# A spectral layer and a convolution block on 8 cores: the second prelu as one maximum, with its scattering copies split between ScalarE and VectorE

## The chip, the cores and the metric

The kernel runs on the 8 cores of one Trainium2 chip, four on each of its two dies. Every core computes two of the 16 images; no core waits for another. The metric is the device time in microseconds (us) of the slowest core, from the launch of the program to its end. The tensor engine is called TensorE or PE, its weight loads PEld; VectorE is DVE, ScalarE is ACT, GpSimd is POOL, and SP (SyncE) issues most transfers.

## The reference

Two layers stand behind each other. The first is spectral: a Hartley transform over the rows and columns of each image, of which 20x20 modes are kept, a 64x64 channel mix per mode, the transform back, a Gaussian blur over all four axes (images and channels too), and a mask that zeroes the image's middle columns.

```python
x_ht = dht_2d(x)
out_ht = out_ht.at[:, :, :M1, :M2].set(compl_mul2d(x_ht[:, :, :M1, :M2], w1))
y = dht_2d(out_ht) / (H * W)
y = gaussian_smoothing_4d(y)
return y * mask                     # mask = |fftfreq(W)| <= 0.25
```

The second layer is a residual block of two 3x3 convolutions with three batch normalizations and two prelus, whose slopes are one number per channel:

```python
out = _bn(x, bn0_g, bn0_b, bn0_m, bn0_v)
out = _conv3x3(out, w1)
out = _bn(out, bn1_g, bn1_b, bn1_m, bn1_v)
out = _prelu(out, prelu1_a)
out = _conv3x3(out, w2)
out = _bn(out, bn2_g, bn2_b, bn2_m, bn2_v)
out = out + x
out = _prelu(out, prelu2_a)         # where(v >= 0, v, a * v)
```

x is 16x64x128x128 in float32, and so is the output.

## The kernel before

**Stage 1, up to about 140 us.** 32 tiles of x, each of two channels, ten images (the two of the core and four neighbours on each side, for the blur over images) and 128x128 points, come in through a ring of five buffers. ScalarE rounds each to a high part, VectorE forms the rest as a low part (L686), and TensorE multiplies both with the transform's table.

**Stage 2, modes and mix, about 141 to 183 us.** TensorE makes the second transform (L965), ScalarE brings the modes to `hbuf`, VectorE and GpSimd form sums and differences of mirrored modes (`sums_of_mirrored`, L275 and L276), and TensorE mixes the channels in five double rows (L982). After each, ScalarE copies a part out (`diff`, L466) and VectorE adds mirrored parts into `mixed` (`add_mirrored`, L718; five calls of 12, 12, 12, 12 and 18 instructions). VectorE also works out the normalizations: `variances` (L641 to L644), `refine_root` (L649 to L652) and `coefficients` (L660 to L671), between its calls of `add_mirrored`. `scale_ready` lets GpSimd fold the scales into the convolutions' weights (`split_weights`, `w_split`). The smoothing over channels (L1003) waits for the fourth `add_mirrored`, its fourth piece for the fifth.

**Stage 3, inverse transform and first convolution of image 0, about 183 to 212 us**, on TensorE (L1027, L1059), with evacuations on ScalarE (`u_evac` L484 and L487, `u_split`, `z_evac`) and VectorE (`yr_evac` L760 and L762, `u_rest`).

**Stage 4, 18 steps, about 212 to 351 us.** The first convolution and the residual are kept as functions of the columns' modes; each image is worked off in 9 groups of four column pairs (G = 9, B = 2), and step n handles group n. Each engine has its own code for a step (`step`), written by hand, in order; semaphores tie them together. For TensorE step n is: products m1 and m2 of the second convolution (L1109 x12, `conv2` part 0), lifting of group n+4 (L1095), turning of group n+5 (L1071), then products m0 and m3 and the residual (L1109 x12, L1134 x5, `conv2` part 1), and in image 0 pieces of image 1's inverse transform and first convolution. Around it: ScalarE takes the negative part of the lifted group (L531), VectorE makes the first prelu (`prelu1`, L783) and one part of the column transform (L787), GpSimd the other three (L347, L349). ScalarE rounds them to `v_hi` (`hi`, L560 and every third time L562), VectorE forms `v_lo` (`lo`, L794, L796). After part 0 ScalarE copies m1 and m2 to `m12` (L571), GpSimd forms their sum and difference `pq` (L357, L358), and VectorE adds that to the accumulated bank: `sum2` (L814), which gives `y2`, the block's output ahead of the second prelu.

**The second prelu.** ScalarE makes `neg2` = relu(-y2) (`neg_sum`, L538), and VectorE writes neg2*(1-a)+y2 straight to the output buffer `obuf` (`columns`, L832): four instructions of 64 partitions x 256 elements for each group, one for each pair of image half and column parity, because a partition of y2 holds one channel of one column parity, and a partition of obuf one channel of one half of the rows. Written elements lie 512 bytes apart. In the group at the image's edge (g = 4) there are eight smaller ones. In VectorE's step these come after `prelu1` and ahead of `sum2`.

When a whole image's columns are out (`cols_out`), the middle columns are filled by copies (L546, L553, L907), and the image is stored by 8 transfers of 512 KB, of the second image four from SP's queue and four from ScalarE's. A counter lets SP's four go when the first half of the last group's columns is written.

## Time and profile before

| | |
|---|---|
| three runs, median (lowest to highest) | 367.96 us (367.92 to 368.95) |
| profiled execution, its own time | 367.96 us |
| its span on the slowest core (core 3) | 366.3 us |
| spans of the 8 cores | 364.3 to 366.3 us |
| PE, PEld, DVE, ACT, POOL busy | 302.4, 288.5, 282.1, 188.6, 108.5 us |
| mean granted TensorE clock of core 3 | 0.944 |

The span runs from the first instruction to the last. The rest of the execution's own time, 1.7 us, lies around it. A busy time is a sum over stages with different limits, so it does not tell what an engine is worth in one of them; that is read from stretches. A granted clock of 1.00 is TensorE's level of 2.4 GHz, 0.50 that of 1.2 GHz.

### The profile page before, as it was taken

What the parts mean: (1) busy time and instruction counts of PE and PEld (TensorE: products, weight loads), DVE (VectorE), ACT (ScalarE), POOL (GpSimd) and SP (SyncE); (2) the same over time, 40 slices, a digit from 0 to 9 for tenths busy, and PEclk for the clock granted to TensorE, in tenths of its full rate; (3) what the DMA queues carried; (4) which work ended last, traced back from release to release, by engine and by line L of the source; (5) the groups of instructions that cost most, each with busy time, mean ns of one, the idle gap of its engine ahead of it and who ended that gap; (6) DMA issues with size and microseconds to landing.
All of it is one profiled execution on the core that took longest, in us unless ns stands there. A gap on an engine that the chain in (4) does not pass through costs nothing.

```text
span 366.3 us, 6896 instructions; the slowest of 8 cores (364.3 to 366.3 us)
## 1 busy us (share of the span) xinstructions
PE 302.4 (83%) x2336; PEld 288.5 (79%) x2336; DVE 282.1 (77%) x401; ACT 188.6 (51%) x275; POOL 108.5 (30%) x115
## 2 busy tenths in 40 slices
PE   0899899989999999999789999997879969678200
PEld 0899899989999898999688799897769968678200
DVE  0678788877888791588851699999998999998930
ACT  2667677676767670011075777664554655443200
POOL 7000000000000000438600567455463674654300
PEclk9999999999999999999899999999998978969855
DMA  7999999999999999910000000000000029200068
GB/s 194 333 338 329 338 341 327 317 338 325 344 343 331 320 338 319 330 66 0 2 2 1 2 0 2 3 1 0 2 0 2 3 57 314 90 0 3 0 187 271
DMA packets 13402, 59.64 MB, mean 163 GB/s; under 512 B 1724, under 2 KB 2488, under 8 KB 12344
## 3 DMA queue, kind: packets, MB, share of 16 engines
q1 hardware_dynamic: 13048, 57.10, 47.6%
q10 hardware_dynamic: 320, 2.10, 1.7%
q8 instruction: 20, 0.33, 0.3%
q14 instruction: 14, 0.11, 0.1%
HBM read 50.80 MB, written 8.39 MB: 162 GB/s over the span
## 4 chain that ended last, share of the span: by engine, by line
DVE 30%; DMA 28%; PE 17%; issue 13%; ACT 4%; POOL 2%; SPq 1%; DVEq 1%; ACTq 0%; POOLq 0%
DMA ring<-in_x_dram 28%; DVE obuf L832 8%; DVE v_lo L794 5%; PE bank L1059 4%; PE bank L965 3%; DVE y L814 2%; DVE x_lo L686 2%; DVE mixed L718 2%; ACT x_hi L442 2%; PE bank L945 2%; DVE act_f L783 2%; DVE v_lo L796 1%; PE bank L1003 1%; PE bank L1109 1%; PE bank L1027 1%
## 5 line engine op out<-in xcount | busy, mean ns | idle before, releaser
L686 DVE TENSOR_TENSOR x_lo<-ring,x_hi 128x1280 fp32r<-128x1280 f32 x64 | 94.4, 1487 | 16.5 <-ACT x_hi L442 15.8
L442 ACT ACTIVATE x_hi<-ring 128x1280 fp32r<-128x1280 f32 x64 | 81.6, 1276 | 40.1 <-DMA ring<-in_x_dram 39.7
L945 PE MATMUL bank<-x_hi,fwd_split 128*80 128x256 f32 x640 | 85.4, 285 | 16.1 <-ACT x_hi L442 15.8
L945 PEld LDWEIGHTS bank<-x_hi,fwd_split 128*80 128x80 f32 x640 | 77.6, 151 | 19.7 <-issue 19.5
L832 DVE SCALAR_TENSOR_TENSOR obuf<-neg,coef,y 64x256 f32<-64x256 f32 (+2 forms) x80 | 63.8, 798 | 1.0
L1109 PE MATMUL bank<-v_hi,w_hi 128*128 128x256 f32 x144 | 44.3, 307 | 12.7 <-DVE v_lo L796 9.1
L951 PE MATMUL bank<-x_lo,fwd_split 128*80 128x256 f32 x320 | 44.4, 285 | 0.0
L275 POOL TENSOR_TENSOR xx<-hbuf 64x40 f32<-64x40 f32 (+1 forms) x8 | 2.5, 310 | 141.6 <-ACT hbuf L450 138.5
L1109 PE MATMUL bank<-v_lo,w_hi 128*128 128x256 f32 x144 | 41.8, 290 | 0.0
L1109 PE MATMUL bank<-v_hi,w_lo 128*128 128x256 f32 x144 | 41.7, 290 | 0.0
L1109 PEld LDWEIGHTS bank<-v_hi,w_hi 128*128 128x128 f32 x144 | 28.8, 200 | 14.3 <-issue 14.1
L951 PEld LDWEIGHTS bank<-x_lo,fwd_split 128*80 128x80 f32 x320 | 37.5, 149 | 0.0
L357 POOL TENSOR_TENSOR pq<-m 128x256 f32<-128x256 f32 x18 | 21.4, 1188 | 47.0 <-DVE y L814 41.1
L347 POOL TENSOR_TENSOR v_f<-act_f 128x512 f32<-128x512 f32 x18 | 22.4, 1246 | 36.2 <-DVE act_f L783 36.2
L1109 PEld LDWEIGHTS bank<-v_lo,w_hi 128*128 128x128 f32 x144 | 28.9, 201 | 0.3
L1109 PEld LDWEIGHTS bank<-v_hi,w_lo 128*128 128x128 f32 x144 | 28.7, 199 | 0.0
L794 DVE TENSOR_TENSOR v_lo<-v_f,v_hi 128x1024 fp32r<-128x1024 f32 x18 | 27.2, 1509 | 0.2 <-ACT v_hi L560 0.2
L538 ACT ACTIVATE neg<-y 128x512 f32<-128x512 f32 x18 | 11.4, 633 | 29.4 <-DVE y L814 29.4
L675 DVE COPY tbuf<-bank 128x160 f32<-128x160 f32 x32 | 14.4, 450 | 12.4 <-PE bank L926 12.4
L560 ACT ACTIVATE v_hi<-v_f 128x1024 fp32r<-128x1024 f32 x18 | 19.0, 1054 | 8.5 <-PE bank L1134 7.6
L982 PE MATMUL bank<-xx,ring 128*128 128x112 f32 x200 | 22.5, 275 | 0.0
L982 PEld LDWEIGHTS bank<-xx,ring 128*128 128x128 f32 x200 | 22.4, 192 | 0.0
(121 smaller groups left out, 504.9 us busy)
## 6 DMA issues: line engine op xcount, KB each, us to landing
ring<-in_x_dram SPq DMA_DIRECT2D x64, 640.0 KB, 16.8
ring<-in_wmix_dram SPq DMA_DIRECT2D x10, 640.0 KB, 18.6
out_dram<-obuf SPq DMA_DIRECT2D x12, 512.0 KB, 6.2
out_dram<-obuf ACTq DMA_DIRECT2D x4, 512.0 KB, 10.4
w_f<-in_wconv_dram SPq DMA_DIRECT2D x1, 768.0 KB
f_sb<-in_f2tab_dram SPq DMA_DIRECT2D x1, 487.0 KB, 18.8
prow_sb<-in_prow_dram SPq DMA_DIRECT2D x1, 256.0 KB, 17.5
fwd_sb<-in_fwd_dram SPq DMA_DIRECT2D x1, 220.0 KB, 3.0
```

What stands on the lines that cost most here:

```text
L347: pool.tensor_tensor(v[:, :, 0:4:3, :], a[:, :, 0:N].rearrange("p e (h s) -> p e s h", s=2), a[:, :, 2:2 + N].rearrange("p e (h s) -> p e ...
L357: pool.tensor_tensor(pq[:, :, 0], m12[:, :, 0], m12[:, :, 1], ALU.add)
L442: act.activation(x_hi[:, n % 2, part], ring[:, n % XR, part], ACT.Copy).then_inc(x_hi_ready, 1)
L560: last = act.activation(v_hi[:, at:at + 4], v_f[:, (G * b + j) % AR], ACT.Copy)
L686: dve.tensor_tensor(x_lo[:, n % 2, part], ring[:, n % XR, part], x_hi[:, n % 2, part].bitcast(F32), ALU.subtract).then_inc(x_lo_ready, 1)
L794: last = dve.tensor_tensor(v_lo[:, at:at + 4], v_f[:, n % AR], v_hi[:, at:at + 4].bitcast(F32), ALU.subtract)
L832: last = dve.scalar_tensor_tensor(dst.rearrange("p h e -> p e h"), sneg, C2[rows, :], spos, ALU.mult, ALU.add)
L945: pe.matmul(full, fwd_split[:, t, i * NF:i * NF + BF], x_hi[:, n % 2, i * XW:(i + 1) * XW], start=i + t == 0, stop=False)
L951: last = pe.matmul(full, fwd_split[:, 0, i * NF:i * NF + BF], x_lo[:, n % 2, i * XW:(i + 1) * XW], start=False, stop=i == BI - 1)
L982: last = pe.matmul(flat[:, at:at + MIX_WIDE], ring[:, n % XR, m * 128:(m + 1) * 128], xx[cut][:, x_at:x_at + MIX_WIDE], start=True, stop=True)
L1059: last = pe.matmul(bank[:, z_bank(b, n), 0:12 * NP], w[:, 2 * kh + t, :], v[:, 12 * k + t:12 * k + t + 12, :], start=m == 0, stop=m == len ...
L1109: last = pe.matmul(halves[m], w[:, 2 * m + t, :], v[:, at:at + 4, m, :], start=t == 0 and k == 0 and m == ms[0], stop=t == 1 and k == 2 an ...
```

## The change

1. **Second prelu.** `sum2` is followed by `final_sum`: y3 = max(a*y2, y2), one VectorE instruction of 128x512. That is the prelu for slopes up to 1. For slopes above 1 the channel is computed with its sign turned: the sign (+1 or -1) goes into the second convolution's weights, B2 and the residual `yr`, and is taken back when the result is scattered. `neg2` and its ScalarE instruction go.
2. **Scatter.** `columns` is now four copies for a group, with the sign as a factor, of the same shapes as before: three on ScalarE, one on VectorE. `cols_out` becomes two counters, one for each engine. The last group's half no longer has a count of its own, and SP's and ScalarE's last stores wait for both counters.
3. **Order.** VectorE's step n does `lo`, then `finish(n-1)` (`sum2`, `final_sum` and its one copy), then `prelu1`; the sum of a group comes one step after its products. ScalarE's step n has the three copies of group n-1 where `neg_sum` was, ahead of the middle copies (`fill_last`) and of `hi`.
4. **Coefficients.** pcol and prow are loaded ahead of f2tab and carry the slopes as a row; `variances` and the square root come ahead of the modes, `refine_root`, the new `signs` and `coefficients` between and behind the sums of mirrored modes, ahead of the first `add_mirrored`. Nine dependent instructions on single columns become three on three columns. GpSimd multiplies the row of the second convolution with the sign (one instruction more) and waits for `signs_ready`.
5. The 14 matmuls without a use, `keep_busy(BUSY_MIXED)` (L934, behind the mix), go. `yr_evac` multiplies with the sign instead of copying.

```diff
+SCATTERED_BY_ACT, SCATTERED_BY_DVE = ((0, 0), (0, 1), (1, 0)), ((1, 1),)
-BUSY_ROWS, BUSY_TURNED, BUSY_MIXED = 3, 3, 14
+BUSY_ROWS, BUSY_TURNED = 3, 3
...
+        def column_pieces(n, pieces):
+            b, g = n // G, n % G
+            e = 4 * g + 1
+            for e0, ne in [(e, 4)] if g != 4 else [(e, 1), (e + 2, 2)]:
+                w0 = 2 * e0 + 92 if e0 < EPAD else 2 * (e0 - EPAD - 1)
+                q = (e0 - e) * N
+                for half, par in pieces:
+                    src = y3[par * C:(par + 1) * C, n % 2, q:q + ne * N].rearrange(
+                        "p (e h) -> p e h", e=ne)[:, :, half * 64:half * 64 + 64]
+                    dst = obuf[half * C:(half + 1) * C, b, :, w0 + par:w0 + par + 2 * ne - 1:2]
+                    yield dst.rearrange("p h e -> p e h"), src, SIGN2[par * C:(par + 1) * C]
...
             pool.wait_ge(scale_ready, 1)
+            pool.wait_ge(signs_ready, 2)
...
             take_rows(NX - 1)
+            act.wait_ge(inv_ready, 1)
+            act.activation(root[:, :], inv[:, :], ACT.Sqrt).then_inc(root_ready, 1)
...
-            def neg_sum(n):
-                act.wait_ge(y2_ready, n + 1)
-                if n >= 2:
-                    act.wait_ge(cols_out, n - 1)
-                act.activation(neg2[:, n % 2], y2[:, n % 2], ACT.Relu, scale=-1.0).then_inc(neg2_ready, 1)
+            def columns(n):
+                act.wait_ge(y3_ready, n + 1)
+                for dst, src, sign in column_pieces(n, SCATTERED_BY_ACT):
+                    last = act.activation(dst, src, ACT.Copy, scale=sign)
+                last.then_inc(cols_out[0], 1)
...
-                if G * b + g > 0 and g + LA < more:
-                    neg_sum(G * b + g - 1)
+                if G * b + g > 0 and g >= 0:
+                    columns(G * b + g - 1)
...
+            def final_sum(b, g):
+                n = G * b + g
+                dve.wait_ge(y2_ready, n + 1)
+                if n >= 2:
+                    for written in cols_out:
+                        dve.wait_ge(written, n - 1)
+                dve.scalar_tensor_tensor(y3[:, n % 2], y2[:, n % 2], A2, y2[:, n % 2], ALU.mult, ALU.max).then_inc(y3_ready, 1)
...
             def step(b, g, more):
                 lifted = g + LA >= more
-                if 0 <= g + LO + lifted < more:
-                    lo(b, g + LO + lifted)
+                if g + LO >= 0 and not lifted:
+                    lo(b, g + LO)
+                if g > 0:
+                    finish(b, g - 1)
+                if lifted and g + LO + 1 < more:
+                    lo(b, g + LO + 1)
...
-            keep_busy(BUSY_MIXED)
             pe.wait_ge(consts_in, 16 * NC_CONST)
```

How the instructions stand. First VectorE in a step of the second image (step 11): `v_lo` is `lo`, `y<-pq,bank` is `sum2`, `obuf` the scatter. Before:

```order
L794 TENSOR_TENSOR v_lo<-v_f,v_hi 128x1024
L783 SCALAR_TENSOR_TENSOR act_f<-neg,coef,bank 128x4x128
L787 TENSOR_TENSOR v_f<-act_f 128x4x64
L832 SCALAR_TENSOR_TENSOR obuf<-neg,coef,y 64x4x64 x4
L814 TENSOR_TENSOR y<-pq,bank 128x4x2x64
```

And now:

```order
L821 TENSOR_TENSOR v_lo<-v_f,v_hi 128x1024
L841 TENSOR_TENSOR y<-pq,bank 128x4x2x64
L851 SCALAR_TENSOR_TENSOR y<-y,pcol_sb 128x512
L857 TENSOR_SCALAR obuf<-y,coef 64x4x64
L810 SCALAR_TENSOR_TENSOR act_f<-neg,coef,bank 128x4x128
L814 TENSOR_TENSOR v_f<-act_f 128x4x64
```

Three of the four scattering instructions are gone, the maximum (L851) is new, and the sum stands ahead of the first prelu, for the group one earlier.

ScalarE in the same step: `m` is the copy of m1 and m2, `neg<-bank` the lifted group's negative part, `obuf<-obuf` a middle copy, `v_hi` is `hi`. Before:

```order
L571 ACTIVATE m<-bank 128x512
L531 ACTIVATE neg<-bank 128x512
L522 ACTIVATE zt<-bank 126x512
L538 ACTIVATE neg<-y 128x512
L553 ACTIVATE obuf<-obuf 128x16x58
L560 ACTIVATE v_hi<-v_f 128x1024
```

And now:

```order
L592 ACTIVATE m<-bank 128x512
L551 ACTIVATE neg<-bank 128x512
L542 ACTIVATE zt<-bank 126x512
L557 ACTIVATE obuf<-y,coef 64x4x64 x3
L574 ACTIVATE obuf<-obuf 128x16x58
L581 ACTIVATE v_hi<-v_f 128x1024
```

One instruction on 128x512 became three on 64x256, between the turned group and `hi`.

## Rows read from the trace of the kernel before

**Rows 1.** Four stretches, core 3: length; busy PE, PEld, DVE, ACT, POOL; clock; DMA.

```profile
215.00:286.00 71.00, 64.02 (x474) 60.65 (x473) 67.76 (x88) 41.73 (x76) 38.79 (x37) 0.98 0.00 1
286.00:325.00 39.00, 29.15 (x209) 28.28 (x208) 38.12 (x46) 21.51 (x33) 23.48 (x21) 0.88 0.36 109
325.00:351.00 26.00, 15.18 (x105) 14.52 (x104) 24.32 (x37) 7.48 (x11) 9.29 (x10) 0.83 0.00 1
178.00:182.00 4.00, 3.56 (x18) 3.59 (x19) 3.69 (x21) 0.60 (x1) 2.21 (x3) 0.61 0.00 0
```

**Rows 2.** Chain that ended last, shares of the span by engine.

```profile
DVE 30%; DMA 28%; PE 17%; issue 13%; ACT 4%; POOL 2%; SPq 1%; DVEq 1%; ACTq 0%; POOLq 0%
```

**Rows 3.** Groups by line and shape, 205 to 367 us: count, busy us, mean ns.

```profile
L832 DVE SCALAR_TENSOR_TENSOR obuf<-neg,coef,y 64x256 f32<-64x256 f32 x64 | 55.9, 873 | 0.7
...
L794 DVE TENSOR_TENSOR v_lo<-v_f,v_hi 128x1024 fp32r<-128x1024 f32 x18 | 27.2, 1509 | 0.2 <-ACT v_hi L560 0.2
...
L783 DVE SCALAR_TENSOR_TENSOR act_f<-neg,coef,bank 128x512 f32<-128x512 f32 x17 | 12.5, 737 | 3.7 <-ACT neg L531 3.7
L814 DVE TENSOR_TENSOR y<-pq,bank 128x512 f32<-128x512 f32 x18 | 12.4, 687 | 1.4 <-PE bank L1134 0.8
L538 ACT ACTIVATE neg<-y 128x512 f32<-128x512 f32 x18 | 11.4, 633 | 29.4 <-DVE y L814 29.4
...
L796 DVE TENSOR_TENSOR v_lo<-v_f,v_hi 128x256 fp32r<-128x256 f32 x6 | 5.6, 931 | 0.0
...
L553 ACT ACTIVATE obuf<-obuf 128x928 f32<-128x928 f32 x4 | 3.9, 966 | 0.0
```

**Rows 4.** ScalarE in time: `m12` of steps 0, 2, 9 and 14.

```profile
214.86 0.58 ACT L571 ACTIVATE m<-bank 128x512 f32<-128x512 f32 x1
...
229.69 0.58 ACT L571 ACTIVATE m<-bank 128x512 f32<-128x512 f32 x1
...
286.24 0.58 ACT L571 ACTIVATE m<-bank 128x512 f32<-128x512 f32 x1
...
325.03 0.60 ACT L571 ACTIVATE m<-bank 128x512 f32<-128x512 f32 x1 [1.32 <-PE bank L1109]
```

**Rows 5.** Chain in order of time, TensorE's pieces: start, us, instructions.

```profile
197.95 1.37 PE bank L1059 x6
...
279.19 1.41 PE bank L1109 x12
280.60 0.44 PE bank L1086 x4
...
283.79 0.77 PE bank L1134 x5
```

**Rows 6.** Timeline: image 1's inverse transform, ScalarE's copies with strided writing, `hi`.

```profile
217.63 3.57 PE L1027 MATMUL bank<-ytab_sb,ring 128*128 128x136 f32 x30
...
187.10 1.15 ACT L484 ACTIVATE u<-bank,coef 128x238 f32<-128x238 f32 x2 [0.17 <-PE bank L1027]
...
213.38 1.06 ACT L560 ACTIVATE v_hi<-v_f 128x1024 fp32r<-128x1024 f32 x1 [0.56 <-POOL v_f L349]
```

**Rows 7.** Timeline 150 to 184 us: normalization, mix and smoothing.

```profile
165.34 1.59 DVE L660 TENSOR_TENSOR coef<-root,pcol_sb 128x1 f32<-128x1 f32 x1
...
173.00 0.47 ACT L466 ACTIVATE diff<-bank 64x80 f32<-64x80 f32 x2 [3.99 <-PE bank L982]
...
173.29 8.60 DVE L718 TENSOR_TENSOR mixed<-bank,diff 64x4 f32<-64x4 f32 x42
...
178.44 5.22 PE L1003 MATMUL bank<-cblur_sb,mixed 128*128 128x128 f32 x30 [2.29 <-DVE mixed L718]
```

**Rows 8.** Timeline, end: issue of the last stores.

```profile
350.25 4.68 SPq L286 DMA_DIRECT2D out_dram<-obuf  x4
351.59 5.17 ACTq L286 DMA_DIRECT2D out_dram<-obuf  x4
```

**Rows 9.** Timeline: GpSimd's `pq`, one of its two halves, of step 15.

```profile
333.63 0.74 POOL L357 TENSOR_TENSOR pq<-m 128x256 f32<-128x256 f32 x1 [1.07 <-DVE y L814]
```

More of the change, by code:

```diff
@@ L304, in _ @@
                 load(n)
+            for dst, src in ((pcol_sb[:, :], pcol), (prow_sb[:, :, :], prow)):
+                sp.dma_start(dst, src).then_inc(norm_in, 16)
             sp.dma_start(f2_sb[:, :], f2tab).then_inc(f2_in, 16)
@@ L699, in _ @@
                 last.then_inc(dve_sums, 1)
+                if cut == 0:
+                    refine_root()
+            signs()
+            coefficients()
             products = flat[:, 0:KH * MIX_ROW].rearrange("q (i n) -> q i n", i=KH)[:, :, 0:KH * MG].rearrange(
@@ L736, in add_mirrored @@
                 last.then_inc(mixed_ready, 1)
[L738 to L743 removed]
+            for k in range(KH // 2):
                 add_mirrored(k)
```

127 lines of the change are left out of this document (56 added, 71 removed).

## Prediction, made before the changed kernel ran

> **What bounds the kernel now.** I read the stretches first, because a mean over 366 us mixes stages, then the groups by line, then single steps in time. In the 18 steps of stage 4 VectorE is busy 67.8 of 71 us in image 0, 38.1 of 39 in the first steps of image 1 and 24.3 of 26 at the end [rows 1]; TensorE is busy 90%, then 75%, then 58%. The chain that ended last has VectorE at 30% [rows 2]. Its costliest group is the scatter L832: 55.9 us in 64 full-size instructions of 873 ns [rows 3], and nothing shares it. So the reader is to see one engine that is full, and a second one that is nearly full in image 0 and has room in image 1. That difference decides what the change is worth.
>
> The steps in time: `m12` of step 0 starts at 214.86, of step 2 at 229.69, of step 9 at 286.24, of step 14 at 325.03 [rows 4]: 14.83, 56.55 and 38.79 us. ScalarE's last stores start at 351.59 [rows 8], 26.56 us after step 14.
>
> **TensorE's own need.** A step of TensorE at full clock, with image 1's turning L1086 in it, runs from 279.19 to 283.79+0.77=284.56, 5.37 us; without the 0.44 of L1086 it is 4.93 [rows 5]. A piece of the first convolution is 1.37 (L1059 x6) [rows 5]. Steps 2 to 8 hold nine pieces and two turnings: 7x4.93+9x1.37+0.88=47.7 us, where 56.55 were taken. Steps 0 and 1 hold the inverse transform: two steps and 44 instructions at 3.57/30 [rows 6] are 15.1, where 14.83 were taken, so those two already stand at TensorE.
>
> **Image 0, steps 0 to 8.** VectorE loses four scatters (4x0.87=3.5 us for a step) and gets the maximum and one copy. Neither is in the trace. The maximum on 128x512: L814 of the same size is 0.69, half of L794 0.75; between 0.55 and 1.2, I take 0.65. The copy of 64x256: 0.3 to 0.87, nearest to L832 without its second source, 0.6. VectorE's step is then `lo` 1.51 and a third of 0.93 (L796), `sum2` 0.69, 0.65, 0.6, L783 0.74, L787 0.45: 4.95 us, under TensorE's 6.8 in the mean. TensorE takes over: 47.7 plus 1.1 for a stall here and there instead of 56.55. **-7.7 us.**
>
> **The scatter on ScalarE.** Three pieces of 64x256 replace one instruction of 0.63 (L538). What a piece costs depends on its writing, 512 bytes apart. The nearest row is L484: two instructions of 238 elements with a strided destination and a factor from memory take 1.15 together [rows 6], 0.70 for one and 0.45 from the first to the second. Contiguous, by L538 and L560 (1.06 for 1024, 0.63 for 512, so 0.84 ns for an element), a piece would be 0.42. I take 0.48 from one to the next, 1.45 for three; bounds 1.0 and 2.3 (0.75 each, no overlap). In image 0 ScalarE has 41.7 busy of 71 [rows 1], and the added 0.9 us a step fits under TensorE.
> The Trainium skill (ScalarE: Activation LUTs, What ACT_TABLE_LOAD costs) gives about 280 ns + 0.833 N for an instruction with a factor from memory, and 93 ns of overlap; by it a piece is 0.49 us and the next starts 0.40 behind, three are 1.2. The trace has 0.70 for 238 elements where the formula gives 0.48, so a strided destination costs more here; the sum goes by the trace. Against the change speaks its page VectorE: DVE Perf Modes (The TRN2 errata): work from SBUF pays a fixed price for each instruction, so one instruction cut in three small ones pays it three times. By the two rows on contiguous data that fixed part is about 0.2 us, 0.4 more a step, and it is inside what I take.
>
> **Image 1: a circle takes over.** The order of the code closes one: ScalarE's three copies of group n-1, then `hi(n+3)`; VectorE's step n+1 begins with `lo(n+3)`, which waits for it, then `sum2(n)`, `final_sum(n)`; ScalarE's copies of group n wait for that. Once round: 1.45 + `hi` 1.06 (a tenth more for every third's L562) + `lo` 1.51+0.3 + `sum2` 0.6 + maximum 0.62 (each starts some 0.08 before the end of the one ahead) + two hand-overs of 0.09 = 5.7 us. In image 0 that is under TensorE's 6.8 in the mean, in image 1 it is over TensorE's 4.93. The middle copies lie inside the circle, between the scatter and `hi`: two of 0.9 in step 10, one in each of steps 11 to 13 (L553 0.97 [rows 3]). Steps 9 to 13: 5.7 + 7.5 + 3x6.6 = 33.0 where 38.79 were taken. **-5.8 us.** Bounds from the unknown parts: circle 5.2 to 6.9, so -8 to 0.
>
> **From step 14 to the stores.** Now 26.56 us, with VectorE working off a backlog of scatters. After: TensorE's part 1 of step 14 (4.93-1.41-1.33 for L1095 and L1071 = 2.2), then three steps of 3.6 to the end of the last part 0 without its part 1: 2.2+1.4+2x3.6=10.9. `lo` of group 17 comes out of the last turn of the circle (scatter, middle copy, `hi`, `lo`) and holds step 16 by about 0.8. Then the last group alone: `m12` 0.6, `pq` 2x0.74 [rows 9], `sum2` 0.69, maximum 0.65, three copies 1.7: 5.1 and hand-overs of 0.5. 17.3 us plus 0.9 for the group at the image's edge, whose pieces are six on ScalarE: 18.2. **-8.4 us.**
>
> **Setup.** Before, the fifth `mixed` sum ends at 173.29+8.60=181.89, although the mix's last part is out at 173.47, because coefficients came between the second and the third (a single column took 1.59 in L660 beside GpSimd's work) [rows 7]. Now all that is done by 158 to 160: roots ahead of the modes while VectorE waits for them, signs and coefficients (4+5 short instructions and four on 128x2) behind the sums at 153. Added work there is about 1 us for `signs`, and the first two `mixed` sums start up to 2 us later than before; they catch up at the third, since the mix delivers only every 4.4 us (3.99 idle before each, [rows 7]). The fourth ends at about 171.5, the fifth, 18 of the 42 instructions at 0.205, at 173.5+3.6=177.1: 4.8 earlier. Smoothing starts at once behind the mix at 172.8 instead of 178.44. Its three pieces before the wait ran at a clock of 0.61 in 178 to 182 [rows 1], although the 14 idle matmuls stood before them; now only a wait of about 1.3 us is left, so I count 0.6 for that. **-5.4 us.** Bounds: -7 (no wait, full clock) and -2 (the clock falls at 176 and GpSimd's work, earlier by 7 us, slows the sums). The weights are ready by about 172, which nothing waits for before 186. pcol and prow ahead of f2tab: 263 KB before, 327 now, at most 2 us of transfer at the span's mean of 163 GB/s (the page); f2tab is needed only when the last x tile has been turned, at 141, so nothing. `yr_evac` with a factor instead of a copy reads the same PSUM: nothing.
>
> **Last stores.** Before, SP's four went 1.3 us ahead of ScalarE's [rows 8]. Now all eight wait for all columns. The transfers are bound by bytes behind that, so between 0 and +1.3: **+0.7.**
>
> **Sum.** -7.7-5.8-8.4-5.4+0.7 = -26.6: span 366.3 to 339.7. The execution's own time was 1.7 above its span and equal to the median of the three runs, 367.96; so 341.4, and with 0.6 for the clock, which in image 1 was already 0.88 and 0.83 [rows 1] and will have TensorE waiting 1 to 2 us a step again, **342 us**; its own range 337 to 347.
>
> **Rivals.**
> A. *The circle is slower.* ScalarE's pieces at 0.75 and the maximum and `lo` slowed by GpSimd, which shares time with VectorE (L794 is 1.51 in the mean, though many are 1.22): circle 6.9. Image 1 -0, end -7, image 0 -5.5 as its shorter steps (6.3) become 6.9: 348 to 350. For it: strided writing and the second source of the maximum. Against: VectorE's load falls by a third, so GpSimd meets it less.
> B. *The clock falls.* TensorE waits in each step of image 1; for 286 to 325 the clock was 0.88 [rows 1], that is a quarter of the time at the lower level. At 1.2 GHz a step of 4.93 takes up to 9.9, above the circle; half of image 1's steps so, by 3 us each, give 352 to 355. Against: TensorE is busier after the change (4.93 of 6.6 against 4.93 of 7.8).
> C. *TensorE alone bounds.* If `lo` and the scatter overlap more than I see (pieces at 0.35, `lo` at 1.22), image 1's steps come to 5.3 and the end to 16: 335 to 337.
> D. *The setup gain is lost* to GpSimd's weights beside the sums, the rest as forecast: 346.
> E. *Slower than before.* ScalarE's scattering is the place. If a piece costs p, a step takes about 4.25+3p. It meets the 8.1 us of a step now at p = 1.28 us, and with setup and end the whole is slower from about 1.45; at 1.5 it would be about 375. Against: that is three times the pace of L484 and above the 0.87 that L832 takes on VectorE with two sources and GpSimd beside it.
>
> **How the numbers follow.** Forecast 0.50, A 0.15, B 0.12, C 0.12, D 0.06, E 0.03; 0.02 for something else in which the gain is gone, at about 367. The time of the likeliest is 342. The range takes in C, A, D and the lower part of B: 335 to 352. Within 0.3% is what a measurement of this kernel can hardly tell from no change: 1.1 us. Faster 0.95, same 0.01, slower 0.04.
>
> **What would show it.** Right: VectorE under 80% in 215 to 280; `m12` steps of image 0 at 6.3 and 7.7; in image 1 `lo` waiting for `hi` or the scatter for `final_sum`; smoothing at about 173; last scatter at about 324. A piece on ScalarE over 0.6 from one to the next, or a clock under 0.8 in image 1, makes it wrong upward; VectorE still above 90% would say that the maximum and its copy cost far more than taken.

## The result, and the profile after

The changed kernel takes 367.6 us (median of 20 runs, 366.7 to 369.0); the kernel before, on the same chip, 368.9 (median of 19 runs). Executions in which the cores of one die ran at a lower granted clock than the others are left out of this median and of all those below. The ratio is 0.9965, its 95% interval 0.9953 to 0.9977: faster by a third of a per cent. The forecast was 342 us. The profiled execution of the changed kernel has a span of 366.5 us on its slowest core, core 0, and an own time of 368.05. The one of the kernel before was 0.9 us under its median and this one 0.5 over, so the two spans, 366.3 and 366.5, do not show the 1.3 us between the medians.

First the same stretches as in [rows 1]: the windows of the kernel after, in the same columns.

```profile
215.00:286.00 71.00, 64.05 (x460) 60.49 (x460) 53.43 (x69) 53.43 (x94) 33.18 (x34) 0.95 0.00 1
286.00:325.00 39.00, 27.73 (x203) 25.81 (x201) 28.34 (x33) 26.85 (x40) 22.00 (x22) 0.96 0.36 109
325.00:351.00 26.00, 14.45 (x88) 13.74 (x88) 13.95 (x20) 16.12 (x25) 7.04 (x8) 0.80 0.03 6
178.00:182.00 4.00, 3.67 (x32) 3.70 (x33) 1.43 (x3) 1.08 (x4) 3.07 (x3) 1.00 0.02 4
```

VectorE is now busy 53.4 of 71 us where it had 67.8: the load went away as the change says. But ScalarE has 53.4 too, TensorE the same 64 as before (90%), and in image 1 no engine is above 73%. VectorE is no longer full, nobody else has become so, and the time is the same: something makes the engines wait for one another. The waits of VectorE, ScalarE and TensorE (215 to 351 us; engine, line, releaser: total, times, longest) name it:

```profile
ACT obuf L557 <- DVE y L851: 32.8, 16, 3.4
...
DVE v_lo L821 <- ACT v_hi L581: 12.7, 8, 4.0
...
PE bank L1116 <- DVE act_f L810: 9.2, 6, 2.7
PE bank L1130 <- ACT m L592: 8.0, 5, 3.7
...
DVE v_lo L821 <- ACT v_hi L583: 5.2, 3, 2.5
```

ScalarE's scatter waits for VectorE's maximum 16 times, VectorE's `lo` waits for ScalarE's `hi` 11 times, where before it waited 0.2 us in all (L794 in [rows 3]), and TensorE waits for what stands behind either. That is the circle that the prediction expected for image 1 only. What its parts cost (groups with their shapes, 200 to 351 us):

```profile
L557 ACT ACTIVATE obuf<-y,coef 64x256 f32<-64x256 f32 x48 | 35.8, 746 | 28.9 <-DVE y L851 28.5
L821 DVE TENSOR_TENSOR v_lo<-v_f,v_hi 128x1024 fp32r<-128x1024 f32 x18 | 24.5, 1363 | 18.0 <-ACT v_hi L581 12.7 <-ACT v_hi L583 5.2
L851 DVE SCALAR_TENSOR_TENSOR y<-y,pcol_sb 128x512 f32<-128x512 f32 x18 | 19.8, 1102 | 4.4 <-DVE y L841 4.0 <-ACT obuf L557 0.2
L857 DVE TENSOR_SCALAR obuf<-y,coef 64x256 f32<-64x256 f32 x16 | 10.9, 683 | 1.7
```

And one clean turn of it in time, in image 0, ScalarE's rows and then VectorE's:

```profile
248.88 2.31 ACT L557 ACTIVATE obuf<-y,coef 64x256 f32<-64x256 f32 x3 [1.86 <-DVE y L851]
251.21 1.06 ACT L581 ACTIVATE v_hi<-v_f 128x1024 fp32r<-128x1024 f32 x1
...
255.72 0.82 ACT L557 ACTIVATE obuf<-y,coef 64x64 f32<-64x64 f32 x2 [1.36 <-DVE y L851]
```

```profile
252.37 1.23 DVE L821 TENSOR_TENSOR v_lo<-v_f,v_hi 128x1024 fp32r<-128x1024 f32 x1 [1.43 <-ACT v_hi L581]
253.51 0.68 DVE L841 TENSOR_TENSOR y<-pq,bank 128x512 f32<-128x512 f32 x1
254.44 1.19 DVE L851 SCALAR_TENSOR_TENSOR y<-y,pcol_sb 128x512 f32<-128x512 f32 x1 [0.24 <-DVE y L841]
```

From scatter to scatter 6.84 us: three pieces 2.33, `hi` 1.06, `lo` 1.14 to the next start, the sum with the wait of 0.24 behind it 0.93, the maximum 1.19, and hand-overs. Each row starts where the one before lets it. The prediction had this turn at 5.7.

The steps, read off `m12` (L592) of steps 0, 2, 9 and 14, which answer [rows 4], and the last stores, which answer [rows 8]:

```profile
210.53 0.58 ACT L592 ACTIVATE m<-bank 128x512 f32<-128x512 f32 x1
...
228.07 0.58 ACT L592 ACTIVATE m<-bank 128x512 f32<-128x512 f32 x1
...
284.50 0.58 ACT L592 ACTIVATE m<-bank 128x512 f32<-128x512 f32 x1
...
325.29 0.58 ACT L592 ACTIVATE m<-bank 128x512 f32<-128x512 f32 x1
...
349.62 5.59 SPq L302 DMA_DIRECT2D out_dram<-obuf  x4
349.63 6.47 ACTq L302 DMA_DIRECT2D out_dram<-obuf  x4
```

The balance in us, before, forecast, after:

| stretch | before | forecast | after |
|---|---|---|---|
| start to `m12` of step 0 | 214.86 | 209.5 | 210.53 |
| steps 0 to 8 | 71.38 | 63.6 | 73.97 |
| steps 9 to 13 | 38.79 | 33.0 | 40.79 |
| step 14 to the last stores | 26.56 | 18.2 | 24.34 |
| last stores to the end | 14.7 | 15.4 | 16.9 |

So 4.3 us were won ahead of stage 4, 2.4 were lost in it, and 2.2 behind it, each read on the slowest core. The other cores say how far such a reading carries. Steps 0 to 8 come in two lengths some 1.6 us apart: 69.9 us on seven cores and 71.4 on the one shown before, 72.3 to 72.6 on four cores and 74.0 on four after, so 2.4 to 2.6 were lost there like for like. Steps 9 to 13 and 14 to the stores agree within 0.4 us on all cores. From the last stores to the end, core by core, the change adds 0.5 to 1.7 us, 1.5 in the median, and not 2.2. The setup's rows, which answer [rows 7]:

```profile
155.07 0.16 DVE L687 TENSOR_TENSOR coef<-root,pcol_sb 128x3 f32<-128x3 f32 x1 [0.17 <-DVE prow_sb L672]
...
174.60 3.59 DVE L750 TENSOR_TENSOR mixed<-bank,diff 64x4 f32<-64x4 f32 x18 [2.00 <-ACT diff L486]
...
178.33 0.91 PE L1024 MATMUL bank<-cblur_sb,mixed 128*128 128x128 f32 x6 [1.71 <-DVE mixed L750]
```

Two of the three instructions L660 took 1.59 us, each beside an instruction of GpSimd; L687, in place of all three, takes 0.16 at 155, where GpSimd is idle, the fifth `mixed` sum is 18 instructions that end at 178.2 instead of 42 that end at 181.9, and TensorE's clock in 178 to 182 is 1.00 instead of 0.61.

### The profile page after: what moved, and what is told of

Same layout as the page of the kernel before. It is cut to its first block, busy times and chain, and to the rows that moved or that the text cites. A ratio compares the mean times of both kernels' runs of the same rounds, so it can differ in the third digit from the quotient of the medians.

```text
span 366.5 us, 6900 instructions; the slowest of 8 cores (360.8 to 366.5 us)
## 1 busy us (share of the span) xinstructions
PE 300.8 (82%) x2322; PEld 286.2 (78%) x2322; DVE 246.3 (67%) x356; ACT 217.3 (59%) x317; POOL 102.3 (28%) x116
## 4 chain that ended last, share of the span: by engine, by line
PE 27%; DMA 26%; DVE 15%; ACT 14%; issue 10%; POOL 2%; DVEq 1%; SPq 0%; ACTq 0%; POOLq 0%
DMA ring<-in_x_dram 26%; PE bank L1004 6%; ACT obuf L557 6%; PE bank L967 4%; PE bank L1080 4%; DVE y L851 4%; ACT v_hi L581 3%; DVE x_lo L713 3%; PE bank L1048 3%; PE bank L987 3%; DVE y L841 2%; DVE v_lo L821 2%; ACT x_hi L463 2%; PE bank L1130 2%; PE bank L973 2%
## 5 line engine op out<-in xcount | busy, mean ns | idle before, releaser
L713 DVE TENSOR_TENSOR x_lo<-ring,x_hi 128x1280 fp32r<-128x1280 f32 x64 | 94.6, 1488 | 18.3 <-ACT x_hi L463 17.5
L557 ACT ACTIVATE obuf<-y,coef 64x256 f32<-64x256 f32 (+2 forms) x60 | 41.4, 689 | 33.3 <-DVE y L851 32.8
L821 DVE TENSOR_TENSOR v_lo<-v_f,v_hi 128x1024 fp32r<-128x1024 f32 x18 | 24.5, 1363 | 18.0 <-ACT v_hi L581 12.7
L1116 PE MATMUL bank<-lift_sb,zt 126*128 126x128 f32 x144 | 20.5, 287 | 9.8 <-DVE act_f L810 9.8
L1116 PEld LDWEIGHTS bank<-lift_sb,zt 126*128 126x128 f32 x144 | 18.5, 199 | 11.5 <-issue 11.3
L374 POOL TENSOR_TENSOR pq<-m 128x256 f32<-128x256 f32 x18 | 13.6, 756 | 49.7 <-DVE y L841 42.4
L851 DVE SCALAR_TENSOR_TENSOR y<-y,pcol_sb 128x512 f32<-128x512 f32 x18 | 19.8, 1102 | 4.4 <-DVE y L841 4.0
## 6 DMA issues: line engine op xcount, KB each, us to landing
prow_sb<-in_prow_dram SPq DMA_DIRECT2D x1, 320.0 KB, 19.2
```

Source lines behind the costliest of these rows:

```text
L557: last = act.activation(dst, src, ACT.Copy, scale=sign)
L713: dve.tensor_tensor(x_lo[:, n % 2, part], ring[:, n % XR, part], x_hi[:, n % 2, part].bitcast(F32), ALU.subtract).then_inc(x_lo_ready, 1)
L821: last = dve.tensor_tensor(v_lo[:, at:at + 4], v_f[:, n % AR], v_hi[:, at:at + 4].bitcast(F32), ALU.subtract)
L851: dve.scalar_tensor_tensor(y3[:, n % 2], y2[:, n % 2], A2, y2[:, n % 2], ALU.mult, ALU.max).then_inc(y3_ready, 1)
L1116: last = pe.matmul(bank[:, Z1_BANK, q * N:(q + 1) * N], zt[:, q * 128:(q + 1) * 128], lift_sb[:, :], start=True, stop=True)
```

## Experiments

Every ratio is to the kernel before, measured alongside on the same chip, with its 95% interval. "The changed kernel" is the one of the diff above; where nothing is said, an experiment starts from it. The stretches of the profiled executions stand together in a table at the end of this section.

**1. `hi` ahead of the scatter.** ScalarE's scatter and middle copies move behind `hi` in the step:

```
-                if G * b + g > 0 and g >= 0:
-                    columns(G * b + g - 1)        # and the middle copies
                 if 0 <= g + HI < more:
...
                     hi(b, g + HI)
+                if G * b + g > 0 and g >= 0:
+                    columns(G * b + g - 1)        # and the middle copies
```

> ScalarE does hi of group n+3 ahead of the three scattering copies and the middle copies; nothing else differs from the changed kernel. Theory 1 (the circle: scatter on ScalarE, hi, lo, sum2, final_sum, scatter): the scatter leaves the circle, steps 9 to 13 fall from 40.8 us to about 30, steps 0 to 8 from 74 to about 66, total about 347 us. Theory 2 (no circle, the steps are long because ScalarE's copies at 0.75 us and the maximum at 1.19 us are added work, or because the clock falls): the order changes nothing, 366 to 369 us, and VectorE still waits for v_hi.

Measured: 352.9 us (352.2 to 353.8, 4 runs), ratio 0.955 [0.951, 0.958]. The same instructions in another order are 4.2% faster than the changed kernel. ScalarE's scatter then waits for the maximum 6.5 us instead of 32.8, and `lo` waits 1.0 us for `hi` instead of 17.9. What `hi` now waits for is TensorE:

```profile
ACT v_hi L581 <- PE bank L1155: 11.7, 8, 2.1
ACT obuf L557 <- DVE y L851: 6.5, 6, 1.9
```

The gain lies where image 1 is: steps 9 to 13 take 31.9 us instead of 40.8, the end 19.9 instead of 24.3. Steps 0 to 8 take 72.0 where 66 had been expected: there `hi` waits 9.6 of those 11.7 us, and the scatter stands behind it.

**2. The group before finished ahead of `lo`.** VectorE makes the sum, the maximum and its copy first, then `lo`; ScalarE is as in the changed kernel:

```
-                if g + LO >= 0 and not lifted:
-                    lo(b, g + LO)
                 if g > 0:
                     finish(b, g - 1)
+                if g + LO >= 0 and not lifted:
+                    lo(b, g + LO)
```

> VectorE's step does sum2, final_sum and its copy of group n-1 ahead of lo of group n+2; ScalarE is as in the changed kernel. Theory 1: the circle is cut at another place, since final_sum no longer stands behind a lo that waits for hi; about 350 us, steps 9 to 13 about 33 us. Theory 2: nothing, 366 to 369 us.

Measured: 352.7 us (352.3 to 354.1, 3 runs), ratio 0.953 [0.949, 0.958]. Another edge of the same circle, on another engine, is cut and 4% come back again, but not all from the same place. Steps 9 to 13 fall to 32.5 us, as with cut 1: that two cuts with nothing in common but the circle both take 8 to 9 us out of these five steps is what shows the circle in image 1. In steps 0 to 8 this cut takes 8.2 us out (65.8 instead of 74.0), cut 1 only 2.0; at the end cut 1 gains 4.4 and this one nothing (24.9). The window from step 2 to step 9, columns as in [rows 1]:

```profile
228.49:278.26 49.77, 47.84 (x347) 44.76 (x346) 43.33 (x55) 42.33 (x73) 27.17 (x29) 1.00 0.00 1
```

With this cut TensorE is busy 47.8 of 49.8 us at full clock, where the prediction had a need of 47.7 and a time of 48.8. Image 0 was held by the circle, and without it TensorE sets the pace as forecast.

**3. The setup part alone.** The kernel before, with the earlier roots and coefficients, the earlier load of `pcol` and `prow` and without the 14 idle matmuls; second prelu and scatter as before.

```
-            variances()
-            add_mirrored(0)
-            refine_root()
-            add_mirrored(1)
-            coefficients()
-            for k in range(2, KH // 2):
+            for k in range(KH // 2):
```

> The kernel before with only the setup part of the change: small tables loaded earlier, square root and coefficients ahead of the first mixed sum, coefficients together, the 14 idle matmuls gone; second prelu and scatter as before. If the setup is worth what its rows say (m12 of step 0 about 5 us earlier) and nothing later takes it back: 363 us, ratio 0.987. If the steps give it back (a wait later on absorbs it): 366 to 368 us.

Measured: 365.0 us (4 runs, 364.0 to 365.7), ratio 0.987 [0.984, 0.991]. The setup is worth 1.3%, 4.8 us of 369.7. The whole change is worth 0.35%, so the rest of it, prelu and scatter, costs about 0.9%, 3.5 us. The small difference between the kernels is two large effects that cancel.

**4. Two pieces on ScalarE, two on VectorE.**

```
-SCATTERED_BY_ACT, SCATTERED_BY_DVE = ((0, 0), (0, 1), (1, 0)), ((1, 1),)
+SCATTERED_BY_ACT, SCATTERED_BY_DVE = ((0, 0), (0, 1)), ((1, 0), (1, 1))
```

> The changed kernel with two scattering copies on ScalarE and two on VectorE. Theory 1: the circle loses one ScalarE piece of 0.76 us in about 17 turns, and VectorE has room: 13 us less at most, about 357 us, since TensorE's steps of 7.7 in image 0 are not shortened. Theory 2 (added work counts wherever it is, VectorE is the fuller engine): same or slower, 367 us or more.

Measured: 364.6 us, ratio 0.986 [0.983, 0.989], 1.0% or 3.8 us below the changed kernel, for 0.75 us less on ScalarE in each of 17 turns. The gain is smaller than 17x0.75 and smaller than the 10 us expected; the piece is now ahead of `act_f` and `lo` on VectorE, which may be why, and no run shows it. `lo` still waits 6.5 us for `hi`.

**5. GpSimd's products behind the maximum.**

```
-                    pool.wait_ge(y2_ready, g)
+                    pool.wait_ge(y3_ready, g)
```

> The changed kernel, but GpSimd's two products m*row function of group n+? (L374, L375) wait for the semaphore of the maximum of the group before instead of that of the sum y2, so they never start beside the maximum. In the changed kernel the maximum (128x512) takes 1.18 to 1.19 us wherever a product of GpSimd starts together with it and 0.75 where none does. Theory 1 (GpSimd's work beside it takes the time; the circle scatter, hi, lo, sum, maximum sets the steps): the maximum falls to 0.75 in nearly every step, the products start 0.75 to 1.0 us later, which nothing waits for in the middle steps; some of the 0.43 us a step is given back because the products then stand beside the VectorE instruction behind it (act_f or lo). Total 361 to 366 us where the changed kernel has 367.6, ratio to the kernel before 0.98 to 0.995. Rival (the maximum simply costs 1.19 on fresh data in SBUF): it stays 1.19 and the time stays at 367 to 368. Rival 2 (the products are on the path to the sum): the time rises by 0.3 to 0.5 us a step, 371 or more.

Measured: 364.0 us (363.6 to 364.6), ratio 0.985 [0.982, 0.988]. The two groups (columns as above):

```profile
L857 DVE TENSOR_SCALAR obuf<-y,coef 64x256 f32<-64x256 f32 x16 | 15.2, 951 | 1.7
...
L851 DVE SCALAR_TENSOR_TENSOR y<-y,pcol_sb 128x512 f32<-128x512 f32 x18 | 13.6, 758 | 4.4 <-DVE y L841 4.2
```

The maximum fell from 1102 to 758 ns in the mean and the copy behind it rose from 683 to 951: what GpSimd takes from VectorE is moved, not saved (with the smaller copies of the edge group the two have 32.6 us of VectorE in the changed kernel and 32.3 here). It still gains 1.15% or 4 us, since the maximum is in the circle and the copy is not. The Trainium skill (GPSIMD Engine Reference, Key points) says that GpSimd shares its SBUF interfaces with VectorE and that the contention is with instructions that run in a 2-port performance mode or have two SBUF inputs; the maximum has two, and this run agrees on it. The copy reads one tensor and a factor, and by these rows it is slowed too; in which mode it runs no row shows.

**6. Both cuts** (1 and 2 together).

> The two cuts of the circle together: ScalarE makes v_hi before it scatters the group before, and VectorE finishes the group before (sum, maximum, copy) before it makes v_lo. Theory 1 (one circle, and either cut opens it): the second cut finds nothing of the circle left; what remains is TensorE's need in image 0 and the busy time of VectorE and ScalarE in image 1, so the time stays within 2 us of the single cuts: 350 to 354 us, ratio 0.945 to 0.96. Rival (two separate delays, each worth 16 us): another 8 to 16 us less, 337 to 345. Rival 2 (the orders spoil each other, since v_lo now comes after the work on y and v is late for TensorE): 356 or more.

Measured: 348.7 us (348.2 to 349.1), ratio 0.943 [0.941, 0.945]: about 4 us below either cut alone, and below the 350 to 354 that theory 1 had. That either cut opens the circle wholly was wrong. From step 0 to step 14 the pair takes 98.5 us (up to 100.3 on other cores, with an end that much shorter) and cut 2 alone 98.3, where cut 1 has 103.9 and the changed kernel 114.8; so up to there cut 2 does it all, and cut 1 adds its gain at the end, 21.8 us for 24.9. The window from step 2 to step 9:

```profile
227.22:279.02 51.80, 49.20 (x357) 45.87 (x356) 44.36 (x57) 42.01 (x74) 27.00 (x28) 1.00 0.01 1
```

It is 2.0 us longer than with cut 2 alone, but it also holds ten more of TensorE's instructions: ScalarE copies `m12` of step 9, which ends the window, later against TensorE's work. From TensorE's first product of the second convolution to its last piece of image 1's first convolution it is 60.8 us here and 60.9 with cut 2 alone, 65.4 with cut 1, and 69.0 in the changed kernel.

**7. The middle copies of image 1 behind `hi`**, the scatter still ahead of it.

```
                 if G * b + g > 0 and g >= 0:
                     columns(G * b + g - 1)
-                if G * b + g == G * (B - 1) + 1:
-                    fill()                        # and fill_last
...
                     hi(b, g + HI)
+                if G * b + g == G * (B - 1) + 1:
+                    fill()                        # and fill_last
```

> The changed kernel, but ScalarE's middle copies of image 0 (two of 0.9 us in step 10, one in each of steps 11 to 14) stand behind hi instead of between the scatter and hi; the scatter stays ahead of hi. Theory 1 (what lies between scatter and hi is in the circle): image 1 from step 9 to the stores gets shorter by about 0.9 us for each of four to six copies, less what they then hold up behind hi (the evacuations of m and z, 0.9 later): 3 to 5 us, so 362.5 to 364.5 us, and nothing changes in image 0. Rival (image 1 is bound by something else, such as the busy time of ScalarE or the low clock): no change, 367 to 368.

Measured: 365.6 us (364.8 to 366.3), ratio 0.988 [0.986, 0.991]. Steps 0 to 8 take 73.9 as after; from step 9 to the stores 61.6 us instead of 65.1. One turn, with the copy (L574) now outside (timeline of ScalarE):

```profile
305.95 2.24 ACT L557 ACTIVATE obuf<-y,coef 64x256 f32<-64x256 f32 x3 [1.16 <-DVE y L851]
308.21 1.06 ACT L581 ACTIVATE v_hi<-v_f 128x1024 fp32r<-128x1024 f32 x1
309.18 0.96 ACT L574 ACTIVATE obuf<-obuf 128x928 f32<-128x928 f32 x1
...
312.72 2.30 ACT L557 ACTIVATE obuf<-y,coef 64x256 f32<-64x256 f32 x3 [1.12 <-DVE y L851]
```

6.77 us a turn; the same turn of the changed kernel goes from 304.92 to 312.53, 7.61. The difference is the copy's 0.9. By the ratios the kernel is 0.8% or 3.1 us below the changed one, at the lower edge of the 3 to 5 expected.

**8. What a piece costs.** The second piece reads the first one's partitions; the second half's pieces run in the other order of elements.

```
+                    if (half, par) == (0, 1):
+                        src = y3[0:C, ...]          # par 0 again
...
+                    elif half == 1:
+                        yield dst, src.rearrange("p e h -> p h e"), ...
```

> A look at what a piece of the scatter costs. The changed kernel, but (a) ScalarE's second piece reads the same 64 partitions as the first (and so copies the first again; the odd columns of the first half are then not the reference's), (b) the pieces of the second half (ScalarE's third and VectorE's one) run in the other order of elements: four neighbours 8 bytes apart in the inner loop and the rows 512 bytes apart in the outer one, instead of the rows inside. Theory 1 (an address step of 512 bytes in the inner loop costs time for each element on ScalarE): the third piece falls from 0.75 to 0.5 us or less, the second stays. Rival (changing the start partition keeps a piece from overlapping the one ahead): the second starts 0.2 to 0.3 us before the end of the first, and the third still lasts 0.75. Rival 2 (0.75 is what 256 elements from 64 partitions cost with a factor from memory, whatever the order): nothing changes. The total is within 3 us of 367.6 in the last case and 3 to 6 less in the first.

The total, 366.1 us in one run, says nothing at this size. In the trace, three pieces of one step in the changed kernel, and then of this one (in the second fence each row names the pieces from its own start on: all three, the last two, the last):

```profile
248.88 0.76 ACT L557 ACTIVATE obuf<-y,coef 64x256 f32<-64x256 f32 x1 [1.86 <-DVE y L851]
249.65 0.77 ACT L557 ACTIVATE obuf<-y,coef 64x256 f32<-64x256 f32 x1
250.43 0.76 ACT L557 ACTIVATE obuf<-y,coef 64x256 f32<-64x256 f32 x1
```

```profile
250.33 2.06 ACT L563 ACTIVATE obuf<-y,coef 64x256 f32<-64x256 f32 x3 [2.32 <-DVE y L857]
250.89 1.50 ACT L563 ACTIVATE obuf<-y,coef 64x256 f32<-64x256 f32 x2
251.63 0.76 ACT L563 ACTIVATE obuf<-y,coef 64x256 f32<-64x256 f32 x1
```

The second piece, now with source and destination on the same partitions as the first, starts 0.56 us behind it and not 0.77. The third has the other destination half, starts 0.74 behind the second, and lasts 0.76 in the other element order as well. So a piece lasts 0.75 us whatever the order, and the overlap of 0.2 is lost when the pieces change partitions. The rival on the start partition was right, theory 1 on the stride of the inner loop was not. Either change is enough by itself: in the changed kernel the second piece differs from the first in its source (and factor) alone, the destination stays, and it starts 0.77 behind; here the third differs from the second in its destination alone, and in its element order, and starts 0.74 behind. The Trainium skill (ScalarE: Activation LUTs, What ACT_TABLE_LOAD costs) gives 186 ns + 0.833 ns for each element, 93 ns more for a factor from memory, and an overlap of 93 ns. By that such an instruction is estimated at 0.49 us; the duration in the trace is half as much again, and of the overlap the changed kernel has none.

**9. The prediction's own prices.** Two pieces on ScalarE (1.5 us, where 1.45 had been taken for three), GpSimd's products behind the maximum (0.75; 0.65 had been taken). The third piece is left out.

```
+SCATTERED_BY_ACT, SCATTERED_BY_DVE = ((0, 0), (0, 1)), ((1, 1),)
+                    pool.wait_ge(y3_ready, g)
-                             obuf[t * C:(t + 1) * C, b, rows]...
+                             obuf[0:C, b, rows]...
```

> The changed kernel at the prices that the prediction had taken: ScalarE's third piece of the scatter is left out (the even columns of the second half of each image are not computed; the stores of the second half send the first half's rows, of the same size), so that two pieces take 1.5 us, near the 1.45 taken for three; and GpSimd's products wait for the maximum, so that it takes 0.75 instead of 1.19 (taken: 0.65). If the prediction failed by its prices alone, its sum comes back: steps 2 to 8 at TensorE's need, turns of 5.9 us in image 1, 342 to 345 us. If its structure failed too (image 0 was priced as TensorE's need, although ScalarE's split of u stands between scatter and hi there, and VectorE's rest of u ahead of lo, so that the circle is over TensorE's need in image 0 as well), image 0 stays at 70 us or more for steps 0 to 8 and only image 1 and the end get shorter: 354 to 359 us. The two orders with hi first or the sum first, which take image 0 down to about 66 with pieces of 0.75, speak for the second.

Measured: 362.2 us (361.3 to 363.1, 3 runs), ratio 0.979 [0.973, 0.984]. This number misleads by the end: all stores read the first 64 partitions, and the last ones then take longer.

```profile
338.36 6.92 ACTq L302 DMA_DIRECT2D out_dram<-obuf  x4
```

They start at 338.36, 11.3 us ahead of the changed kernel's, but the span ends 22.2 us later (360.6) and not 16.9. Read to the stores, stage 4 lasts 127.8 us where the changed kernel has 139.1 and the forecast had 114.8. So with the prices as taken 11.3 of the 24.3 us come back and 13.0 don't: prices and structure failed by about half each. Six of the eight cores are 1.6 us better still in steps 0 to 8 (67.2 us, not 68.8), which leaves the structure at least 3.6 us of its miss there.

**10. The end of image 1, with both cuts.** The last three groups are scattered two pieces on ScalarE and two on VectorE, each of the two queues of stores waits for its own half, and the last middle copy moves from step 14 to step 15.

```
+FILL_AT = 2, 3, 4, 6
+TAIL_BY_ACT, TAIL_BY_DVE, TAIL = ((0, 0), (0, 1)), ((1, 0), (1, 1)), 15
...
+            act.wait_ge(cols_out[0], TAIL)
+            act.wait_ge(cols_out[1], G * B)
```

> The kernel with both cuts of the circle, and the end of image 1 changed in three ways: the last three groups' pieces are two on ScalarE (first half of the rows) and two on VectorE (second half), SP's last stores of the first half wait for ScalarE's pieces and ScalarE's of the second half for VectorE's, and the last middle copy moves from step 14 to step 15. With both cuts, ScalarE's three pieces took 2.19 at the very end with VectorE idle behind its one of 0.44, and TensorE waited 2.06 us for the evacuation of m in step 15, which stood behind six pieces and a middle copy. Theory (in the end of image 1 the scatter on ScalarE stands in line ahead of m and of the stores): the last stores start 2.5 to 4 us earlier, 344.5 to 346.5 us, ratio to before 0.932 to 0.938. Rival (what ends last there is the clock and TensorE, and the stores are bound by bytes): 348 to 349 as with both cuts alone.

Measured: 346.1 us (345.9 to 349.3), ratio 0.937 [0.932, 0.942]. From step 14 to ScalarE's last stores 19.2 us instead of 21.8; SP's go 0.6 later. The gain over 6 is 2.6 us in the medians, and the two intervals overlap a little. The cores settle it: from `m12` of step 0 to the end of the span the eight of this kernel take 133.0 to 134.2 us, the eight of 6 take 135.0 to 136.6.

**11. The same with GpSimd's products behind the maximum.**

> The same as the kernel with both cuts and the changed end, and GpSimd's products wait for the maximum instead of the sum ahead of it. On the changed kernel that took the maximum from 1.10 to 0.76 in the mean and gave 1.1% in the ratio to before, since the maximum was in the circle. Theory (with the circle cut, 0.35 us of VectorE a step is worth little, and at the very end, where VectorE waits for GpSimd's products, the later start costs about as much): within 1.5 us of the same kernel without it. Rival (the maximum bounds image 1 still, through VectorE's 33 of 39 us): 2 to 4 us less.

Measured: 347.6 us (347.3 to 348.2, 3 runs), ratio 0.940 [0.936, 0.944]: by the ratios no difference from 10, and by the cores (134.7 to 136.4 us from `m12` of step 0 to the end) between one and two us slower. What was worth 4 us while the maximum was in the circle is worth nothing with the circle cut. Best of all runs is 10, about 6% below both kernels.

**12. The long step 7.**

```
+                if g == G - 2 and more > G:
+                    yt_evac(b + 1, TURN_Y_AT[g])      # ahead of lo, not behind the scatter
```

> The changed kernel, with one instruction of VectorE moved: in step 7 of image 0 it copies the turned y out of PSUM (0.69 us) at the beginning of the step, ahead of lo, instead of behind lo, sum, maximum and scatter. TensorE's next pieces of the first convolution wait for that copy; in the kernel before and in the changed one they waited 2.6 and 2.06 us, and 8 of the 12 instructions behind the wait then ran at the lower clock (0.62 us instead of 0.39), so step 7 lasts 12.3 and 11.1 us among steps of 6.3 to 9.6. TensorE has turned that y at 266.7, where VectorE is waiting for v_hi. Theory (the long step 7 is a wait of its own, neither VectorE's load nor the circle, and my forecast of image 0 at TensorE's need had missed it): step 7 falls from 11.1 to 7.5 to 8.5, total 363.5 to 365.5 us, ratio to before 0.985 to 0.99. Rival (the time is only moved to steps 8 and 9, since the circle or z's evacuation is late anyway): steps 7 to 9 together stay at 24.4, total 367 to 368.

Measured: ratio 0.9935 [0.991, 0.996], the changed kernel has 0.9965 [0.995, 0.998]; the intervals overlap, so a gain in the total is not shown. TensorE's wait of 2.06 us and the low clock behind it are gone:

```profile
270.91 0.40 PE L1082 MATMUL bank<-u_hi,w_hi 128*128 128x504 f32 x1
```

In the changed kernel the same instruction is

```profile
272.21 0.61 PE L1080 MATMUL bank<-u_hi,w_hi 128*128 128x504 f32 x1 [2.06 <-DVE yt L828]
```

Step 7 falls from 11.1 to 9.6 us, but step 4 takes 8.7 where it took 7.8, and from `m12` of step 4 to that of step 10 only 1.0 us is won. Both of my numbers missed: the rival was right that most of the time is the circle's, and this stall lay mostly beside it. With both cuts step 7 takes 7.5 without that edit.

The stretches of the profiled executions in us (steps 0 to 8, steps 9 to 13, step 14 to the last stores on ScalarE's queue, and their sum):

| kernel | 0 to 8 | 9 to 13 | 14 to stores | sum |
|---|---|---|---|---|
| before | 71.4 | 38.8 | 26.6 | 136.7 |
| forecast | 63.6 | 33.0 | 18.2 | 114.8 |
| after | 74.0 | 40.8 | 24.3 | 139.1 |
| 1, `hi` first | 72.0 | 31.9 | 19.9 | 123.8 |
| 2, group before first | 65.8 | 32.5 | 24.9 | 123.2 |
| 3, setup alone | 71.5 | 38.5 | 26.7 | 136.7 |
| 4, two and two | 73.0 | 38.5 | 23.2 | 134.7 |
| 5, products later | 73.2 | 38.2 | 24.6 | 135.9 |
| 6, both cuts | 68.4 | 30.1 | 21.8 | 120.3 |
| 7, middle copies behind | 73.9 | 39.0 | 22.6 | 135.6 |
| 8, what a piece costs | 73.6 | 38.5 | 23.5 | 135.6 |
| 9, as priced | 68.8 | 36.0 | 23.0 | 127.8 |
| 10, both cuts and the end | 68.5 | 30.1 | 19.2 | 117.8 |
| 11, the same, products later | 68.9 | 31.9 | 18.8 | 119.6 |
| 12, step 7 | 73.0 | 40.8 | 24.3 | 138.1 |

Each row is the slowest core of one execution. In steps 0 to 8 other cores of the same execution are up to 3 us shorter or 1 us longer; in 2, 6, 10 and 11 all eight agree within 0.1 us.

## Why the prediction was wrong

It forecast 342 us, range 335 to 352, and 367.6 came. Of the span's 26.8 us between 339.7 and 366.5, 24.3 are in stage 4.

**The scatter's price.** Three pieces were taken at 1.45 us and took 2.3. The bound of 2.3 (0.75 each, no overlap) was exactly what happened, and I had gone to the cheap side because L484 showed 0.45 from one to the next. L484's two instructions stay on the same partitions; the pieces change them, and by experiment 8 that costs the overlap. The same row had 0.70 for one instruction of 238 elements [rows 6], which is the duration a piece then had.

**The maximum's price.** Taken 0.65, measured 1.10 in the mean, 1.19 wherever GpSimd's products start with it, and a wait of 0.24 for its own sum ahead of it, where the prediction had each start a little before the end of the one ahead. The prediction named this in rival A and priced it nowhere in the forecast, though the program releases those products with the same semaphore as the maximum. Experiment 5 shows the cause. With the pieces it makes 11.3 us (experiment 9).

**Image 0 at TensorE's need.** This step failed by itself, as the prices put right in 9 left 67.2 to 68.8 where 63.6 was forecast. The need itself was right: with cut 2 TensorE is busy 47.8 of 49.8 us in steps 2 to 8, where 47.7 and 48.8 were forecast. What was wrong is that TensorE would take over. The circle was put at 5.7 in image 0 also, though ScalarE's split of u stands between its parts there and VectorE's rest of u ahead of `lo`, the group at the edge has six pieces, and every third step has more of `hi` and `lo`. In experiment 9 a turn without extras took 6.04 us (245.37 to 251.41), near the 5.7 plus the wait; the ones with extras took up to 7.7. I compared a bare turn with TensorE's mean step. And steps 0 and 1, put at the 14.8 us they had, took 17.5, and 16.0 even with cut 2; why they stay longer there no run shows.

**Image 1.** The circle was there and closed as drawn, `lo` waiting for `hi` and the scatter for the maximum. Size was off by the two prices, and with the prices put right 36.0 us were left where 33.0 was forecast. One term that I had left out, while I counted ScalarE's middle copies, is VectorE's own of step 10, 2.46 us between its scatter and `lo`: in experiment 9 `lo` starts right behind them, in the changed kernel it still waits 0.73 us for `hi` after them. The rest of the 3.0 us is not taken apart.

**The end.** Forecast 18.2, measured 24.3, and 23.0 at the prices taken. TensorE was taken as the pace; in fact `m12` stands behind pieces and a middle copy on ScalarE, and TensorE waits for it (8.0 us in five waits in the list above, 7.5 of them behind 325 us). Experiment 10, which takes some of that away, has 19.2.

**Setup.** Right within its bounds: -5.4 forecast, -4.3 read in the traces, 4.8 us by experiment 3. The wait behind the fifth sum is 1.71 where 1.3 was forecast, and the clock did not fall.

**The last stores.** +0.7 forecast, +2.2 read on the two slowest cores, +1.5 in the median core by core: SP's stores lost their head start of 1.3 us [rows 8] whole, which is nearly all of the 1.5, and what 2.2 has above it lies between the cores compared. In setup alone, with that head start, the end takes 14.7 us, in the kernels without it 15.9 to 17 (9, 10 and 11, whose stores differ, aside).

**The signs it had named.** VectorE under 80%, `lo` waiting for `hi`, the scatter for the maximum, and a piece over 0.6 from one to the next as the sign of an error upward: all four are in the profile after. Steps of 6.3 to 7.7 in image 0 and a last scatter at 324 are not: the steps took 6.2 to 11.1, the last scatter started at 347.3.

**The rivals.** A had the right parts (pieces at 0.75, maximum beside GpSimd), the right turn of 6.9, and 348 to 350 us (its terms add up to 350.8). It stopped at image 1: it gave image 0 a gain of 5.5 that needs turns of 6.9 with no extras. E, the only one that ends slower, had a price of 1.28 a piece as its point, since it too used a bare turn. With the maximum at its real price the changed kernel is level with the kernel before at pieces of 0.75, setup gain included. The clock, rival B, did not fall where it was feared: 0.96 in 286 to 325, where it had been 0.88 [rows 1]. Elsewhere it was a little lower than before, 0.95 for 0.98 in 215 to 286 and 0.80 for 0.83 in 325 to 351, behind TensorE's waits.

## What to carry to other kernels

When work moves from a full engine to one with room, draw the waits in program order on both before summing loads: here VectorE's busy time in 215 to 351 us fell from 130 to 96 us and hardly anything was won, because the moved work stood ahead of the one instruction that the first engine needs next. Price every turn of such a circle with all that the code issues inside it in that stage, and take for a new instruction the slow bound if a neighbour engine is released by the same semaphore. And measure the parts of a change apart: 0.35% was +1.3% and -0.9%.

## What the hardware showed that I had not expected

- ScalarE's copies of 64x256 with a factor from memory last 0.75 us in either element order. Two of them on the same partitions overlap by 0.2 us; where the source's or the destination's start partition changes they don't (0.74 to 0.77 from one to the next).
- The maximum on 128x512 with two SBUF sources takes 0.75 us alone and 1.19 beside GpSimd; a VectorE copy of 64x256 takes 0.46 alone, 0.73 to 0.75 in its place in the changed kernel, and 0.95 in the mean once GpSimd's products start with it.
- A VectorE instruction that waits for the one right ahead of it mostly starts 0.24 us after that one's recorded end; the maximum did so behind its sum 15 times, 4.0 us in all.
- Stores that read only 64 of the 128 partitions were slower, in the one kernel that had them (9): 22.2 us from issue to the end of the span against 16.9.
